# Reordering the attention stage of a graph-attention and mixture-of-experts kernel on eight cores

## The chip, the cores and the metric

The kernel runs on the 8 cores of one Trainium2 chip. Each core takes one of the 8 graphs of the batch, all with the same weights and the same adjacency matrix, and nothing passes between the cores. The metric is the time of one execution on the device in microseconds (us), that of the slowest core. Five engines of a core work side by side, each through its own queue of instructions in the order in which they were written: TensorE (PE) multiplies, VectorE (DVE) and ScalarE (ACT) work elementwise and can read PE's results, GpSimd (POOL) works elementwise on the on-chip memory alone, and SyncE (SP) issues the transfers. An instruction that waits for a semaphore holds up all that is behind it on its engine.

## The reference

Per graph, x is 1024 x 128. The first half is an attention layer on the normalised rows, with 4 heads of 32 and 8 chunks of 128 keys, the softmax being taken within each chunk:

```python
xn = layernorm(x)
q, k, v = xn @ Wq.T + bq, xn @ Wk.T + bk, xn @ Wv.T + bv      # split into 4 heads
scores = clip(q . k / sqrt(32), -10, 10)                        # 1024 x 8 chunks x 128
scores = where(adj == 0, -10, scores)
ctx = sum over chunks of softmax(scores within the chunk) @ v
out = ctx @ Wo.T + bo + xn
x = x + layernorm(out) * gamma + beta
```

The second half is a feed-forward layer of 8 experts on layernorm(x): gate logits, the best 2 of 8, a softmax over these two, and the weighted sum of relu(x @ W1[e] + b1[e]) @ W2[e] + b2[e]. It too is added to x.

## The kernel before

**Attention.** The 1024 queries are split into two chunks of 512. A step g (there are 16, `G`) is one chunk of queries against one chunk of 128 keys, all 4 heads; steps 0 to 7 are the first chunk of queries. In a step PE makes the scores of the heads in two pairs (`scores(g, pair)`), DVE clips each pair and applies the mask with one instruction (`clip`), ACT takes the exponential (`exp`), PE forms the denominators (`sums`, into `pden`) and the products with v (`context`, into `pctx`), ACT makes the reciprocal as an Ln and an Exp (`ln_sums`, `one_over_sums`), DVE multiplies (`normalise`), and POOL adds the result to the running context (`add_context`). Sums and context of a step come two steps later than its scores, normalise and add_context three. The mask is made from adj by DVE, two steps' worth in one instruction (`make_bound`, 8 times).

**The start.** DVE takes the row statistics of x in two halves (`stats1`, `mean_var1`, `norm1`), PE transposes (`turn_x`) and projects. The parts of q and k for the first 512 columns are laid out per head by PE; those for the second 512 go to DRAM and back (`stack_end` on SP): k's are needed from step 4, q's from step 8. POOL splits the expert weights into an upper and a lower part (`weight_parts`: one tensor_scalar and one tensor_tensor for each of 8 pieces, 4 of W1 and 4 of W2). W2 is loaded over W1 in `w_raw`, piece by piece as the W1 pieces have been split, and SP issues these loads after q's round trip.

**Between the halves.** For the first chunk of queries the output projection (`out_project(0)`) comes after step 11's context on PE and waits for POOL's last addition. Then follow `residual` and `stats2` on DVE, rstd and shift on POOL, `norm(res, ...)` on ACT, `scale_and_add` on POOL, `stats3` on DVE, a second rstd and shift, x2's normalisation, its transposes on PE (`turn_x2`), copies on ACT, `gates` on PE, the choice of the experts on DVE (`choose`), and the transpose of the experts' weights (`turn_comb`). All this shares the queues with steps 11 to 15. The second chunk goes the same way inside the feed-forward stage.

**Feed-forward.** 16 rounds (8 experts for each chunk) of `up`, `relu`, `weighted`, `upper_hidden`, `lower_hidden` and `down`. The change does not touch them.

The order on every engine is written out by hand, as a loop over the step i with conditions on i. On DVE normalise stands between the two clips up to step 10 and ahead of both from step 11 (`NORM_FIRST`). Buffers tie the engines together: scores of a pair wait for the clip of that pair one step before, context(g) for normalise(g-2), sums(g) for ln_sums(g-1), normalise(g) for POOL's addition two steps before (except where a chunk of queries begins).

Of the kernel before, what the change touches and what calls it, by code (L numbers as in the profile page):

```python
# [14 lines left out]
P = 128  # L15
# [47 lines left out]
NORM_FIRST = TB + LAG_NORM  # L63
# [11 lines left out]
def build(nc, t):  # L75
    ctx = ExitStack()
    with ctx:
# [42 lines left out]
        shift2, shift3 = (sb(f"shift{n}", [P, TC]) for n in (2, 3))  # L120
# [94 lines left out]
        s_sh2, s_sh3 = sem("s_shift2"), sem("s_shift3")  # L215
# [26 lines left out]
        def _(sp):  # L242
# [59 lines left out]
        def _(pool):  # L302
# [74 lines left out]
            for n in range(W_PIECES):  # L377
                weight_parts(n)

# [18 lines left out]
            for i in range(G + LAG_NORM):  # L398
                if i == 12:
                    rstd_of(mv2[:, :, :], rstd2[:, :], s_mv2, 1, s_eps2, s_r2)  # L400
                    shift_of(mv2, rstd2[:, :], shift2[:, :], s_r2, s_sh2)
                if i == 13:
                    scale_and_add()
                if i == 14:
                    rstd_of(mv3[:, :, :], rstd3[:, :], s_mv3, 1, s_eps3, s_r3)
                    shift_of(mv3, rstd3[:, :], shift3[:, :], s_r3, s_sh3)
                if i >= LAG_NORM:
                    add_context(i - LAG_NORM)
                if i == 2:
                    residual_terms()  # L410
                    pool.tensor_tensor(gate_bias[:, :], row(R_BG, E), row(R_BIAS, E), ALU.add).then_inc(s_gb, 1)
                if i == 4:
                    pick_rows()
                if i in SPLIT_W2:
                    weight_parts(W_PIECES + SPLIT_W2.index(i))
                if i == 15:
                    pool.wait_ge(s_b2, 16)
                    into_parts(b2_raw[:, :], [part[:, :] for part in b2], 2 * W_PIECES)
# [17 lines left out]
        def _(pe):  # L436
# [47 lines left out]
            def sums(g):  # L484

                pe.wait_ge(s_p, 2 * g + 2)
                if g == 0:
                    pe.wait_ge(s_v, 2)
                else:
                    pe.wait_ge(s_ln, g)  # L490
# [4 lines left out]
            def context(g):  # L495
                qc, k = chunk_of(g)
                if g == 0:
                    pe.wait_ge(s_v, 2)
                    pe.wait_ge(s_hi, 3)
                    pe.wait_ge(s_lo, 3)  # L500
# [58 lines left out]
            scores(0, 0)  # L559
            scores(0, 1)  # L560

            project(1, 1, pctx[0])
            scores(1, 0)
            scores(1, 1)
            project_v(0, pctx[1])
            project_v(1, pden)
            project(0, 1, misc)
            for i in range(1, G + LAG_PV):
                if 1 < i < G:
                    scores(i, 0)  # L570
# [10 lines left out]
                if i == 16:  # L581
                    turn_x2(0)

# [78 lines left out]
        def _(act):  # L662
# [89 lines left out]
            exp(0, 0)  # L752
            for i in range(G + LAG_INV):
                if i == 16:
                    norm(x2, xall, rstd3, shift3, s_sh3, s_x2)
                if 0 < i < G:
                    exp(i, 0)
                if i == 13:
                    norm(res, res, rstd2, shift2, s_sh2, s_ctr)
                if i >= LAG_LN:  # L760
                    ln_sums(i - LAG_LN)
                if i < G:
                    exp(i, 1)
                if i == 0:
                    upper_part(1, 1, pctx[0], 3)
# [54 lines left out]
        def _(dve):  # L820
# [185 lines left out]
            mean_var1(0)  # L1006
            stats1(1, 0)
            norm1(0)
            stats1(1, 1)
            mean_var1(1)  # L1010
            make_bound(0)
            norm1(1)
# [9 lines left out]
            make_bound(2)  # L1022
            clip(0, 0)
            clip(0, 1)
# [111 lines left out]
```

## Time and profile before

| | us |
|---|---|
| median of 3 runs (lowest, highest) | 172.24 (172.03, 173.64) |
| profiled execution | 172.17 |
| span of the slowest core, core 4 | 170.3 |
| spans of cores 0, 2, 6 | 169.0, 169.3, 169.1 |
| spans of cores 1, 3, 5, 7 | 166.1, 164.6, 165.8, 166.5 |
| busy on core 4: PE, DVE, ACT, POOL | 138.4, 124.7, 105.0, 81.5 |

The span runs from the first to the last instruction of a core; the execution is 1.9 us longer than the longest of them. A busy share is a mean over stages with different limits, so the rows below are taken from stages. A row of a timeline gives the start and the duration in us, engine and source line, operation, what is written from what, the shape, the number of merged instructions, and in brackets the idle time before and what ended it. A row of the stretches gives the length of the stretch, the busy us and the number of instructions of PE, PE's weight loads, DVE, ACT and POOL, then PE's granted clock as a share of 2.4 GHz, the share of the transfer engines, and GB/s.

### The profile page before, as it was taken

The page shows a single profiled execution, that of the slowest core. Times are in us where ns is not written, and L with a number is a line of the kernel's source. Part 1 is how long each engine was busy: PE and PEld are TensorE (multiplying, and loading weights), DVE is VectorE, ACT ScalarE, POOL GpSimd, SP SyncE. Part 2 cuts the span into 40 slices and gives each one's busy share as a digit, 9 for nine tenths or more (in the row PEclk, how much of TensorE's full clock was granted, in tenths as well). Part 3 has the DMA queues.
Part 4 walks back from the last instruction along what each step waited for, and adds up shares of the span by engine and source line. Part 5 has one row for each costly group of instructions (what it writes and reads, how often), then busy time and mean ns, then how long its engine had stood idle before and what let it go on. Part 6 is the DMA issues. An engine that isn't in the chain of part 4 may idle for free. (4 is left out here: it accounts for less than half of the span.)

```text
span 170.3 us, 2089 instructions; the slowest of 8 cores (164.6 to 170.3 us)
## 1 busy us (share of the span) xinstructions
PE 138.4 (81%) x646; PEld 75.2 (44%) x646; DVE 124.7 (73%) x212; ACT 105.0 (62%) x171; POOL 81.5 (48%) x83
## 2 busy tenths in 40 slices
PE   6439968499977999757956879799199999999992
PEld 6425625122222222312211226578078776778760
DVE  0257796399998885965455639599977985899991
ACT  3123635678859788337727695583664878768751
POOL 7101999000599435150199423266539535244670
PEclk9965999969999999996597899999855999999999
DMA  4699973969600000000000000039200008500001
GB/s 114 131 297 340 331 257 123 243 188 212 220 5 2 4 0 0 0 2 0 0 0 4 0 0 0 5 35 259 80 2 0 0 4 235 195 5 0 0 0 62
DMA packets 6554, 14.28 MB, mean 84 GB/s; under 512 B 752, under 2 KB 1408, under 8 KB 6416
## 3 DMA queue, kind: packets, MB, share of 16 engines
q1 hardware_dynamic: 6256, 13.68, 27.4%
q10 hardware_dynamic: 288, 0.48, 1.5%
q8 instruction: 5, 0.08, 0.3%
q14 instruction: 5, 0.04, 0.1%
HBM read 12.55 MB, written 1.61 MB: 83 GB/s over the span
## 5 line engine op out<-in xcount | busy, mean ns | idle before, releaser
L696 ACT ACTIVATE probs<-clipped 128x1024 f32<-128x1024 f32 x32 | 33.7, 1054 | 26.4 <-DVE clipped L877 26.3
L425 POOL TENSOR_TENSOR hid_lo<-weighted,hid_hi 128x512 fp32r<-128x512 f32 x21 | 29.4, 1413 | 25.3 <-ACT hid_hi L790 25.3
L877 DVE SCALAR_TENSOR_TENSOR clipped<-scores,adj 128x1024 f32<-128x1024 f32 x32 | 38.1, 1214 | 0.3 <-PE scores L480 0.3
L335 POOL TENSOR_TENSOR ctxs<-ctxs,part_ctx 128x512 f32<-128x512 f32 x14 | 17.9, 1278 | 29.4 <-DVE part_ctx L892 29.4
L480 PE MATMUL scores<-stack_q,stack_k 128*128 128x512 f32 x64 | 25.4, 481 | 7.6 <-DVE clipped L877 7.1
L480 PEld LDWEIGHTS scores<-stack_q,stack_k 128*128 128x128 f32 x64 | 10.4, 203 | 35.8 <-DVE clipped L877 20.6
L492 PE MATMUL pden<-probs,ones 128*32 128x512 f32 x128 | 18.8, 659 | 8.1 <-ACT lnden L703 5.2
L782 ACT ACTIVATE relu<-scores,consts 128x512 f32<-128x512 f32 x32 | 20.2, 684 | 7.2 <-PE scores L598 7.1
L504 PE MATMUL pctx<-probs,v 128*32 128x512 f32 x128 | 18.8, 662 | 0.0
L790 ACT ACTIVATE hid_hi<-weighted 128x512 fp32r<-128x512 f32 x32 | 18.4, 632 | 0.1
L892 DVE TENSOR_TENSOR part_ctx<-pctx,rden 128x512 f32<-128x512 f32 x14 | 9.6, 686 | 9.8 <-issue 7.4
L1070 DVE TENSOR_TENSOR weighted<-relu,spread 128x512 f32<-128x512 f32 x24 | 16.3, 727 | 0.2 <-ACT relu L782 0.2
L1078 DVE TENSOR_TENSOR hid_lo<-weighted,hid_hi 128x512 fp32r<-128x512 f32 x11 | 14.0, 1283 | 2.1 <-ACT hid_hi L790 2.0
L598 PE MATMUL scores<-x_hi,w_hi 128*128 128x512 f32 x32 | 13.5, 423 | 0.0
L598 PE MATMUL scores<-x_lo,w_hi 128*128 128x512 f32 x32 | 13.1, 410 | 0.0
L598 PE MATMUL scores<-x_hi,w_lo 128*128 128x512 f32 x32 | 13.1, 410 | 0.0
L631 PE MATMUL pden<-hid_hi,w_hi 128*128 128x512 f32 x32 | 11.5, 442 | 0.0
L634 PE MATMUL pden<-hid_lo,w_hi 128*128 128x512 f32 x32 | 11.1, 420 | 0.1
L340 POOL TENSOR_SCALAR w_hi<-w_raw 128x512 fp32r<-128x512 f32 x8 | 5.8, 730 | 10.2 <-DMA w_raw<-in_w 10.2
L342 POOL TENSOR_TENSOR w_lo<-w_raw,w_hi 128x512 fp32r<-128x512 f32 x8 | 10.3, 1284 | 0.7
L631 PE MATMUL pden<-hid_hi,w_lo 128*128 128x512 f32 x32 | 10.6, 413 | 0.0
L709 ACT ACTIVATE rden<-lnden 128x512 f32<-128x512 f32 x16 | 9.9, 618 | 0.0
(147 smaller groups left out, 199.8 us busy)
## 6 DMA issues: line engine op xcount, KB each, us to landing
adj<-in_adj SPq DMA_DIRECT2D x8, 512.0 KB, 13.8
spread<-comb_rows_dram SPq DMA_DIRECT2D x12, 256.0 KB, 4.9
w_raw<-in_w SPq DMA_DIRECT2D x1, 1024.0 KB, 13.7
stack_k<-qk_parts SPq DMA_DIRECT2D x4, 256.0 KB, 4.1
stack_q<-qk_parts SPq DMA_DIRECT2D x4, 256.0 KB, 5.5
w_raw<-in_w SPq DMA_DIRECT2D x4, 256.0 KB, 7.3
xall<-in_x SPq DMA_DIRECT2D x2, 256.0 KB, 6.1
out_dram<-lnden SPq DMA_DIRECT2D x4, 128.0 KB, 1.8
```

The source lines that it names most:

```text
L335: pool.tensor_tensor(ctxs[qc][:, :], ctxs[qc][:, :], part_ctx[g % 2][:, :], ALU.add).then_inc(s_add, 1)
L425: pool.tensor_tensor(hid[n % HIDS][1][:, k, :], act_m[n % HIDS][:, k, :], hid[n % HIDS][0][:, k, :].bitcast(F32), ALU.subtract).then_inc(( ...
L480: q = pe.matmul(sc[pair][:, i, :], stack[1][:, h, P * k:P * (k + 1)], stack[0][:, h, QC * qc:QC * (qc + 1)], start=True, stop=True)
L492: q = pe.matmul(pden[DH * h:DH * (h + 1), :], ones[:, :], probs[g % 3][:, h, :], start=True, stop=True)
L504: q = pe.matmul(pctx[g % 2][DH * h:DH * (h + 1), :], v[:, k, DH * h:DH * (h + 1)], probs[g % 3][:, h, :], start=True, stop=True)
L598: q = pe.matmul(sc[n % 2][:, k, :], w[:, e, cols], x[:, :], start=(at == 0), stop=(at == 2))
L631: pe.matmul(pden[:, :], w[:, e, P * k:P * (k + 1)], hi[:, k, :], start=False, stop=False)
L696: act.activation(probs[g % 3][:, heads, :], clipped[g % 2][:, heads, :], ACT.Exp, scale=CLIP / HALF)\
L782: act.activation(act_r[n % 2][:, k, :], sc[n % 2][:, k, :], ACT.Relu, bias=b1[:, e * HC + k:e * HC + k + 1]).then_inc(s_relu, 1)
L790: act.activation(hid[n % HIDS][0][:, k, :], act_m[n % HIDS][:, k, :], ACT.Copy).then_inc(s_hh, 1)
L877: dve.scalar_tensor_tensor(out=clipped[g % 2][:, heads, :], in0=sc[pair][:, :, :], scalar=-HALF, in1=bound[:, qc, k, :].unsqueeze(1).to_br ...
L1070: dve.tensor_tensor(act_m[n % HIDS][:, k, :], act_r[n % 2][:, k, :], weight, ALU.mult)\
```

## The change

- PE makes both pairs of scores of a step in a row, and then sums and context; before, they alternated. `gates(0)` comes after the last context.
- DVE does both clips of a step first and normalise after them, in every step. make_bound comes last in its step, from step 1 on; make_bound(2) leaves the start. `norm1(0)` comes ahead of `stats1(1, 0)`. `residual(0)` and `stats2(0)` move from step 11 to step 12, `stats3(0)` from 13 to 15, each between the two clips.
- The projections of v move from the start to steps 1 and 2, that of q's second half to step 4; k's second half stays in step 0, in another bank.
- The second rstd moves from POOL to ACT, and x2's normalisation from ACT (with a shift) to DVE (`norm3`, as for the second chunk).
- SP loads all of adj first and W1 after it. POOL does `residual_terms` first and then one piece of weights in each of the steps 2 to 9, ahead of the step's add_context, `pick_rows` in step 10 (before: 4) and b2 in step 11 (before: 15). Before, W1's pieces came ahead of the loop and W2's in the steps 5, 6, 11 and 14, behind add_context.

```diff
 # SP
-            for i in range(2):
+            for i in range(ADJ_LOADS):
                 load_adj(i)
             sp.dma_start(w_raw[:, :, :], t["w1"]).then_inc(s_w1, 16)
-            for i in range(2, ADJ_LOADS):
-                load_adj(i)
 # POOL
-            for n in range(W_PIECES):
-                weight_parts(n)
             for i in range(G + LAG_NORM):
-                if i == 12:
+                if i == 1:
+                    residual_terms()
+                    pool.tensor_tensor(gate_bias[:, :], row(R_BG, E), row(R_BIAS, E), ALU.add).then_inc(s_gb, 1)
+                if 2 <= i < 2 + W_PIECES:
+                    weight_parts(i - 2)
+                if 6 <= i < 6 + W_PIECES:
+                    weight_parts(W_PIECES + i - 6)
+                if i == 10:
+                    pick_rows()
+                if i == 11:
+                    pool.wait_ge(s_b2, 16)
+                    into_parts(b2_raw[:, :], [part[:, :] for part in b2], 2 * W_PIECES)
+                if i == 13:
                     rstd_of(mv2[:, :, :], rstd2[:, :], s_mv2, 1, s_eps2, s_r2)
                     shift_of(mv2, rstd2[:, :], shift2[:, :], s_r2, s_sh2)
-                if i == 13:
+                if i == 14:
                     scale_and_add()
-                if i == 14:
-                    rstd_of(mv3[:, :, :], rstd3[:, :], s_mv3, 1, s_eps3, s_r3)
-                    shift_of(mv3, rstd3[:, :], shift3[:, :], s_r3, s_sh3)
                 if i >= LAG_NORM:
                     add_context(i - LAG_NORM)
...
 # PE
-            scores(0, 0)
-            scores(0, 1)
-
-            project(1, 1, pctx[0])
-            scores(1, 0)
-            scores(1, 1)
-            project_v(0, pctx[1])
-            project_v(1, pden)
-            project(0, 1, misc)
-            for i in range(1, G + LAG_PV):
-                if 1 < i < G:
+            for i in range(G + LAG_PV):
+                if i < G:
                     scores(i, 0)
+                    scores(i, 1)
+                if i == 0:
+                    project(1, 1, misc)
+                if i == 1:
+                    project_v(0, pctx[1])
+                if i == 2:
+                    project_v(1, pctx[0])
+                if i == 4:
+                    project(0, 1, misc)
                 if i >= LAG_PV:
                     sums(i - LAG_PV)
-                if i == 17:
-                    gates(0)
-                if 1 < i < G:
-                    scores(i, 1)
-                if i >= LAG_PV:
                     context(i - LAG_PV)
                 if i == 11:
                     out_project(0)
                 if i == 16:
                     turn_x2(0)
+            gates(0)
 # ACT
             for i in range(G + LAG_INV):
-                if i == 16:
-                    norm(x2, xall, rstd3, shift3, s_sh3, s_x2)
-                if 0 < i < G:
+                if i == 17:
+                    copy_x2(0)
+                if i < G:
                     exp(i, 0)
+                if i >= LAG_LN:
+                    ln_sums(i - LAG_LN)
+                if i == 2:
+                    copy_v(1, pctx[0], 5)
                 if i == 13:
                     norm(res, res, rstd2, shift2, s_sh2, s_ctr)
-                if i >= LAG_LN:
-                    ln_sums(i - LAG_LN)
                 if i < G:
                     exp(i, 1)
...
                 if i == 1:
                     copy_v(0, pctx[1], 4)
-                    copy_v(1, pden, 5)
+                if i == 4:
                     upper_part(0, 1, misc, 6)
-                if i == 16:
-                    copy_x2(0)
                 if i >= LAG_INV:
                     one_over_sums(i - LAG_INV)
+                if i == 15:
+                    rstd_of(mv3[:, :, :], rstd3[:, :], s_mv3, 1, s_eps3, s_r3)
 # DVE
             mean_var1(0)
+            norm1(0)
             stats1(1, 0)
-            norm1(0)
             stats1(1, 1)
...
-            make_bound(2)
-            clip(0, 0)
-            clip(0, 1)
-            lower_part(1, 1, pctx[0], 3)
-            for i in range(1, G + LAG_NORM):
-                if 2 <= i < ADJ_LOADS - 1:
-                    make_bound(i + 1)
-                if i == 17:
-                    lower_x2()
-                if i >= NORM_FIRST:
-                    normalise(i - LAG_NORM)
-                if i < G:
-                    clip(i, 0)
-                if LAG_NORM <= i < NORM_FIRST:
-                    normalise(i - LAG_NORM)
-                if i == 11:
+            for i in range(G):
+                clip(i, 0)
+                if i == 12:
                     residual(0)
                     stats2(0)
...
-                if i < G:
-                    clip(i, 1)
-                if i == 1:
+                if i == 15:
+                    stats3(0)
+                clip(i, 1)
+                if i == 0:
+                    lower_part(1, 1, misc, 3)
+                if i == 4:
                     lower_part(0, 1, misc, 4)
-                if i == 13:
-                    stats3(0)
+                if i >= LAG_NORM:
+                    normalise(i - LAG_NORM)
+                if 1 <= i < ADJ_LOADS - 1:
+                    make_bound(i + 1)
+            norm3(0)
+            normalise(G - 3)
+            normalise(G - 2)
+            lower_x2()
+            for step in range(BEFORE_EXP):
+                choose(0, step)
+            normalise(G - 1)
+            for step in range(BEFORE_EXP, TOP_STEPS):
+                choose(0, step)
```

## Rows read from the trace of the kernel before

**Rows 1.** Stretches of attention: us, busy us of PE, PEld, DVE, ACT, POOL; granted clock.

```profile
55.15:65.39 10.24, 10.09 (x64) 2.79 (x61) 8.62 (x10) 8.70 (x12) 3.69 (x3) 1.00 0.01 2
70.19:76.81 6.62, 3.53 (x21) 0.94 (x21) 4.85 (x13) 3.12 (x5) 2.80 (x5) 1.00 0.00 1
76.81:83.35 6.54, 5.61 (x20) 1.23 (x20) 4.08 (x4) 4.60 (x7) 0.15 (x1) 0.58 0.00 0
```

**Rows 2.** Timeline of DVE, late steps: start, us, engine, line, operation, tiles, [idle before].

```profile
70.11 0.69 DVE L897 TENSOR_TENSOR res<-misc,xn 128x512 f32<-128x512 f32 x1
...
72.04 1.19 DVE L877 SCALAR_TENSOR_TENSOR clipped<-scores,adj 128x1024 f32<-128x1024 f32 x1
...
79.88 0.69 DVE L892 TENSOR_TENSOR part_ctx<-pctx,rden 128x512 f32<-128x512 f32 x1 [2.00 <-issue]
```

**Rows 3.** Timeline of ACT in the late steps.

```profile
78.23 1.05 ACT L696 ACTIVATE probs<-clipped 128x1024 f32<-128x1024 f32 x1
79.17 0.62 ACT L709 ACTIVATE rden<-lnden 128x512 f32<-128x512 f32 x1
...
82.70 1.63 ACT L715 ACTIVATE res<-res,shift,rstd 128x128 f32<-128x128 f32 x4
```

**Rows 4.** Timeline of PE: out_project, step 12, x2's transposes, experts' weights.

```profile
68.91 1.16 PE L516 MATMUL misc<-consts,ctxs 128*128 128x128 f32 x8
70.19 0.73 PE L480 MATMUL scores<-stack_q,stack_k 128*128 128x512 f32 x2
...
99.64 0.66 PE L523 MATMUL misc<-ident,x 128*128 128x128 f32 x4 [0.98 <-ACT x L715]
...
107.86 0.62 PE L536 MATMUL misc<-ident,comb 128*40 128x128 f32 x4 [1.28 <-DVE comb L989]
```

**Rows 5.** Timeline of ACT at the start: the first rstd.

```profile
7.14 0.21 ACT L671 ACTIVATE rstd<-mv 128x4 f32<-128x4 f32 x1
```

**Rows 6.** Timeline of DVE: norm1, bounds and the first clips.

```profile
9.20 1.10 DVE L837 TENSOR_SCALAR xn<-xall,mv,rstd 128x128 f32<-128x128 f32 x4
...
21.30 1.63 DVE L865 TENSOR_SCALAR adj<-adj 128x1024 f32<-128x1024 int32 x1
22.85 2.34 DVE L877 SCALAR_TENSOR_TENSOR clipped<-scores,adj 128x1024 f32<-128x1024 f32 x2
...
27.57 2.35 DVE L877 SCALAR_TENSOR_TENSOR clipped<-scores,adj 128x1024 f32<-128x1024 f32 x2
...
47.20 2.44 DVE L865 TENSOR_SCALAR adj<-adj 128x1024 f32<-128x1024 int32 x1
```

**Rows 7.** Timeline of SP's queue: the issues of transfers, not the transfers.

```profile
26.89 0.34 SPq L256 DMA_DIRECT2D qk_parts<-k_hi  x1
...
28.95 1.76 SPq L261 DMA_DIRECT2D stack_k<-qk_parts  x4
32.58 0.34 SPq L256 DMA_DIRECT2D qk_parts<-q_hi  x1
...
37.97 4.43 SPq L275 DMA_DIRECT2D w_raw<-in_w  x4
```

**Rows 8.** Transfers into w_raw (W1 once, W2 four times), issue to landing.

```profile
DMA to landing us min/median/max: 6.1/8.3/13.7
```

**Rows 9.** Timeline of POOL: pick, a weight split, rstd and shift, an addition.

```profile
45.96 1.88 POOL L356 TENSOR_TENSOR pick<-ident 16x1024 fp32r<-16x1024 f32 x1 [2.10 <-DMA stack_q<-qk_parts]
...
66.79 0.62 POOL L340 TENSOR_SCALAR w_hi<-w_raw 128x512 fp32r<-128x512 f32 x1
67.50 1.28 POOL L342 TENSOR_TENSOR w_lo<-w_raw,w_hi 128x512 fp32r<-128x512 f32 x1
72.21 0.24 POOL L306 TENSOR_SCALAR mv<-mv 128x4 f32<-128x4 f32 x1 [3.42 <-DVE mv L908]
...
73.94 0.20 POOL L315 TENSOR_TENSOR shift<-shift,rstd 128x4 f32<-128x4 f32 x1
75.70 1.27 POOL L335 TENSOR_TENSOR ctxs<-ctxs,part_ctx 128x512 f32<-128x512 f32 x1 [1.55 <-DVE part_ctx L892]
```

More of the change, by code:

```diff
@@ L119, in build @@
         rstd2, rstd3 = (sb(f"rstd{n}", [P, TC]) for n in (2, 3))
-        shift2, shift3 = (sb(f"shift{n}", [P, TC]) for n in (2, 3))
+        shift2 = sb("shift2", [P, TC])
         x2 = sb("x2", [P, TC, D])
@@ L214, in build @@
         s_st2, s_mv2, s_eps2, s_r2 = (sem(f"s_{n}") for n in ("stats2", "mean_var2", "var_eps2", "rstd2"))
-        s_sh2, s_sh3 = sem("s_shift2"), sem("s_shift3")
+        s_sh2 = sem("s_shift2")
         s_ctr, s_gm, s_x1 = sem("s_centred"), sem("s_times_gamma"), sem("s_x1")
@@ L398, in _ @@
             for i in range(G + LAG_NORM):
-                if i == 12:
+                if i == 1:
[11 more added lines that the diff above has]
+                if i == 13:
                     rstd_of(mv2[:, :, :], rstd2[:, :], s_mv2, 1, s_eps2, s_r2)
                     shift_of(mv2, rstd2[:, :], shift2[:, :], s_r2, s_sh2)
-                if i == 13:
+                if i == 14:
                     scale_and_add()
-                if i == 14:
-                    rstd_of(mv3[:, :, :], rstd3[:, :], s_mv3, 1, s_eps3, s_r3)
-                    shift_of(mv3, rstd3[:, :], shift3[:, :], s_r3, s_sh3)
                 if i >= LAG_NORM:
                     add_context(i - LAG_NORM)
[L409 to L418, printed above, removed]
             def lower_hidden(n, k):
@@ L486, in sums @@
                 pe.wait_ge(s_p, 2 * g + 2)
-                if g == 0:
-                    pe.wait_ge(s_v, 2)
-                else:
+                if g > 0:
                     pe.wait_ge(s_ln, g)
@@ L764, in _ @@
                 if i == 0:
-                    upper_part(1, 1, pctx[0], 3)
+                    upper_part(1, 1, misc, 3)
                 if i == 1:
                     copy_v(0, pctx[1], 4)
-                    copy_v(1, pden, 5)
+                if i == 4:
                     upper_part(0, 1, misc, 6)
-                if i == 16:
-                    copy_x2(0)
                 if i >= LAG_INV:
                     one_over_sums(i - LAG_INV)
+                if i == 15:
+                    rstd_of(mv3[:, :, :], rstd3[:, :], s_mv3, 1, s_eps3, s_r3)
             exp_difference(0)
@@ L1006, in _ @@
             mean_var1(0)
+            norm1(0)
             stats1(1, 0)
-            norm1(0)
             stats1(1, 1)
             mean_var1(1)
+            norm1(1)
             make_bound(0)
-            norm1(1)
             make_bound(1)
@@ L1021, in _ @@
                     copy_stack(which, h)
-            make_bound(2)
-            clip(0, 0)
-            clip(0, 1)
-            lower_part(1, 1, pctx[0], 3)
-            for i in range(1, G + LAG_NORM):
-                if 2 <= i < ADJ_LOADS - 1:
-                    make_bound(i + 1)
-                if i == 17:
-                    lower_x2()
-                if i >= NORM_FIRST:
-                    normalise(i - LAG_NORM)
-                if i < G:
-                    clip(i, 0)
-                if LAG_NORM <= i < NORM_FIRST:
-                    normalise(i - LAG_NORM)
-                if i == 11:
+            for i in range(G):
+                clip(i, 0)
+                if i == 12:
                     residual(0)
                     stats2(0)
-                if i == 17:
-                    for step in range(AFTER_EXP):
-                        choose(0, step)
-                if i == 18:
-                    for step in range(AFTER_EXP, TOP_STEPS):
-                        choose(0, step)
-                if i < G:
-                    clip(i, 1)
-                if i == 1:
-                    lower_part(0, 1, misc, 4)
-                if i == 13:
-                    stats3(0)
+                if i == 15:
[4 more added lines that the diff above has]
+                if i == 4:
+                    lower_part(0, 1, misc, 4)
+                if i >= LAG_NORM:
[11 more added lines that the diff above has]
+                choose(0, step)
             def weighted(n, k):
```

4 lines of the change are left out of this document (removed).

## The prediction, made before the changed kernel ran

> **What bounds the kernel now.** I went from the slices of the page to the stretches of the attention stage, and from there to the queues of VectorE (DVE), ScalarE (ACT), TensorE (PE) and GpSimd (POOL). All rows are of the slowest core. In the stretch from 55.15 us PE is busy 10.09 of 10.24 us and makes three steps: 3.41 us a step, bound by PE. From 70.19 us a step takes 6.62 and 6.54 us with hardly more work in it [rows 1]. Those late steps run in a ring: normalise stands ahead of both clips, the clips feed the two exp, one_over_sums comes behind them on ACT, and normalise waits for it. The row at 79.88 us shows it: DVE sat idle for 2.00 us and resumed as one_over_sums ended at 79.17 + 0.62 = 79.79 us [rows 2, 3]. Chunk 0's way to the FFN lies in the same queues: the attention output projection starts at 68.91 us, the first scores of step 12 at 70.19, x2 is transposed at 99.64 and the weights of the experts at 107.86 [rows 4]. So 29.45 us go from step 12 to x2's transposes, where four steps bound by PE would need 13.6. What follows 107.86 us is left alone by the change; I carry it over unshifted in itself.
>
> **The start.** norm1(0) no longer stands behind stats1(1, 0), so it starts when its rstd is there, at 7.14 + 0.21 = 7.35 us, not at 9.20 [rows 5, 6]: -1.8. make_bound(2) no longer stands ahead of clip(0, 0): it took 1.63 us at 21.30 and the clip began 1.55 later [rows 6]. clip(0, 0) moves from 22.85 to 19.5 us. (Bounds for the start: 0 if a load holds it, -3.4.)
>
> **From there to the second half of q.** clip(1, 0) comes 27.57 - 22.85 = 4.72 us after clip(0, 0) [rows 6], as now, since exp, upper_part and lower_part of k still lie between: 24.2. clip(2, 0) follows after two clips (2.35) and make_bound(2), which now sits in the loop. Alone that takes about 0.7 us, an estimate from its 1.63 less the wait; it meets POOL's weight splits, so I give it 1.63 again: 28.2. In step 2 project_v and copy_v stand ahead of context(0): one clip (1.19), one exp (1.05), two 512-column ACT operations (0.55 each, near the 0.62 of one_over_sums) and PE's quarter step (1.0) later, scores(3, 0) can start: 32.5, its clip 33.3 [rows 2, 3]. Step 3 costs DVE two clips, a normalise (0.69) and a bound, 3.7: clip(4, 0) at 37.0. project(0, 1) has moved to step 4 and upper_part waits behind both exp and an Ln: 1.2 + 1.05 + 0.55 + 1.05 + 0.7 = 4.55. **q_hi is ready at 41.5**, where it was at 32.6 [rows 7]. So a transfer that had 9 us of slack becomes urgent. DVE sits behind lower_part for it; clip(5, 0) comes at 43.5, steps 5 to 7 cost DVE 3.7 each, and scores(8, 0) is due at 52.
>
> **DMA and POOL, the new wait.** SP issues W2's first piece behind q's round trip. From q_hi's issue to it were 37.97 - 32.58 = 5.4 us; for k, undisturbed, 30.7 - 26.9 = 3.8 to the end of its issues [rows 7]. W2 landed 6.1 to 8.3 us after its issue, by the least and the median of these loads [rows 8]. That puts W2's first piece at 51.4 to 55.2; I take 52.4, nearer k's row, because k's loads are long over by then. q's own second half, issued just before, is due about when scores(8, 0) is: no cost, up to 2 us if late, and then inside the next wait. POOL now has weight_parts ahead of add_context in every step, so from that landing on it does four pieces (66.79 to 68.78: 1.99 each), five additions (1.27) and pick (1.88) [rows 9]: 16.2 us, to 68.6. out_project(0) waits for the last of these additions, and PE gets there at 52 + 4 x 3.41 = 65.6. **PE waits 3.0 us**, with all of step 12 queued behind it. The new scores(12, 0): 68.6 + 1.28 = 69.9, against 70.19. All that was won before is gone here; bounds 66.9 (POOL in time) to 72.7. normalise(5) to (7) also wait for POOL's additions, but POOL's 3.26 a step is no slower than PE's.
>
> **From step 12 on.** Let s be the start of scores(12, 0). clip(12, 0) ends at s + 1.95; residual and stats2 take 72.04 - 70.11 = 1.93, clip(12, 1) 1.19, normalise(9) 0.6 [rows 2]: s + 5.6. POOL adds (1.27) and makes rstd and shift, 72.21 to 74.14, 1.93 [rows 9]: s + 8.8. ACT's norm takes 1.63 [rows 3]: s + 10.4, and exp(13, 1) is queued behind it; with one_over_sums s + 12.0. POOL's scale_and_add (two operations of 1.27) ends at s + 13.0. DVE comes from normalise(11) at s + 12.7, does clip(15, 0), then stats3 (1.24, residual's 0.69 taken off 1.93) and clip(15, 1): s + 16.3. exp, one_over_sums and the small Ln and Exp of rstd3 that moved to ACT (0.55): s + 18.5. norm3 on DVE (1.10, as norm1's row): x2's transposes at s + 19.7, where they were at s + 29.45 [rows 4, 6]. From there to the experts' weights were 8.22 us; gates now comes behind context(15), +0.75. Turned at s + 28.7 = 98.6, against 107.86 [rows 4]: **-9.3**.
>
> **PE's clock.** At 76.81 us the granted clock fell: 0.58 on average in that stretch, part at 2.4 and part at 1.2 GHz, after a stretch in which PE was busy 3.53 of 6.62 us [rows 1]. The wait at out_project looks the same. Cost: nothing if the clock stays, +6 if it halves for two steps of 3.41 and nothing hides it. The steps after s are set by ACT and DVE with some 2 us to spare, so I take +1.
>
> Costed at nothing: W1 loaded behind adj (POOL idles from its third piece until normalise(1), which covers it), residual_terms ahead of the splits (POOL was free), b2 and the bank of project(1, 1). If that cover fails, it adds to POOL's 16.2.
>
> **Sum.** -9.3 + 1.0 = -8.3. The profiled run took 172.17 us, span 170.3, the median of the runs is 172.24: **164 us**, 161.5 to 166.5 if the parts hold.
>
> **Rivals.**
> - **POOL is in time** (W2 lands by 49.4): no wait at out_project, -3, clock kept: 160. Against: the least of rows 7 and 8 is 51.4. Chance 0.14.
> - **The shared port.** make_bound at 47.20 us took 2.44, at 21.30 1.63 [rows 6], with POOL running throughout; alone about 0.7. Six bounds now stand in steps with splits and additions. I count one wait of 0.94; five more of 0.94 to 1.75 make 4.7 to 8.7, of which the wait at out_project hides 3. So +1.7 to +5.7, likeliest 167. For it: both rows. Against: POOL idles while it waits for normalise(1) and for W2, and a bound right behind normalise starts before the addition that normalise releases. Chance 0.15. The Trainium skill (SBUF — State Buffer, section Who interferes with whom) says that the pair of ports is an exclusive lock and that whoever comes second blocks fully; both rows agree, and by that rule alone every bound that meets POOL would pay.
> - **PE at half clock through all late steps:** a step then takes 2 x 3.36 = 6.7 us (10.09 / 3 doubled), four take 26.8 where now they take 6.6 each. Nothing is won: 171.5. Against: 0.58 is the mean of one stretch, right behind one at 1.00, and even there PE did its step's work in 6.54 us. Chance 0.09.
> - **Slower: W2 lands late.** Place: POOL's sixth step, where weight_parts waits for W2's first piece ahead of add_context(3); out_project and with it everything else follows the landing us for us. At 60.7 the whole gain is eaten, from 62.4 on the kernel is over 1% slower (some 176). That needs 21 us from q_hi's issue to the landing where rows give 10 to 14. Chance 0.05.
> - The change is the order of queues; that it doesn't do what it says would show as late steps of 6.6 us again, and is in the third case.
>
> **Chances and range.** Forecast 0.57. Faster by over 1%: 0.57 + 0.14 + 0.15 and a third of the third case, 0.88; within 1% (about what this measurement can tell from no change) 0.07; slower 0.05. The range, 159 to 169.5, takes in the first two rivals and the bounds of the clock and of W2's landing; it leaves out the half clock and the late W2.
>
> **What would show it.** PE's timeline: turn_x(0) at about 8.5 us; a gap of some 3 us ahead of out_project(0), ended by POOL's addition, and scores(12, 0) near 70; from there some 20 us to x2's transposes and four steps without the ring of 6.6; experts' weights near 98.5; the same 62.4 us behind it. The forecast is wrong if POOL ends its additions more than 2 us from 68.6, if a bound in steps 1 to 6 takes over 1 us more than once, if PE's clock is low for more than two steps, or if the FFN doesn't take its 62.4 us again.

## The result, and the profile after

The changed kernel took **164.19 us** (median of 4 runs, 163.4 to 164.58) beside 172.6 us (172.03 to 173.64) for the kernel before on the same chip: a ratio of 0.952, 95% interval 0.947 to 0.956. The profiled execution took 164.58 us; its slowest core is now core 3, span 162.8, and the spans of the others lie between 158.3 and 162.0. Of the ten runs of ring_back below, the comparison keeps the two fastest, 168.19 and 170.33 us, because the other eight (171.37 to 172.4) are over 1.5% slower than the fastest and count as slow executions, so ring_back's time is the least certain one here.

The timeline of PE on core 3 of the kernel after (start, duration, line, tiles, idle time before and what ended it) answers to [rows 4]:

```profile
64.51 1.04 PE L493 MATMUL pctx<-probs,v 128*32 128x512 f32 x8
69.45 1.74 PE L505 MATMUL misc<-consts,ctxs 128*128 128x128 f32 x8 [3.90 <-POOL ctxs L332]
70.84 2.05 PE L473 MATMUL scores<-stack_q,stack_k 128*128 128x512 f32 x4
...
79.00 1.19 PE L473 MATMUL scores<-stack_q,stack_k 128*128 128x512 f32 x4
...
91.03 0.66 PE L512 MATMUL misc<-ident,x 128*128 128x128 f32 x4 [1.07 <-DVE x L921]
...
98.95 0.61 PE L525 MATMUL misc<-ident,comb 128*40 128x128 f32 x4 [1.51 <-DVE comb L975]
```

Step 12 begins at 70.84, hardly other than the 70.19 of before. From it to x2's transposes are 20.2 us in place of 29.45: this is where the gain was made. That distance is 19.98 to 20.20 us on all eight cores (29.45 to 29.59 before), while the start of step 12 differs from core to core, 68.3 to 70.8 us here and 64.6 to 70.2 before. In front of step 12 stands a new wait, 3.90 us at the output projection. The four matmuls of scores right behind the wait took 2.05 us, those at 79.00 took 1.19: PE came out of the wait at the lower of its two clocks. The stretches of the same core (length, then busy us of PE, PE's loads, DVE, ACT, POOL, then the granted clock) answer to [rows 1]:

```profile
56.50:65.50 9.00, 8.94 (x59) 2.63 (x58) 8.23 (x9) 8.19 (x12) 8.75 (x10) 1.00 0.00 0
65.50:69.40 3.90, 0.05 (x4) 0.00 (x0) 1.23 (x2) 2.54 (x4) 3.90 (x4) 1.00 0.00 0
69.45:76.00 6.55, 6.12 (x30) 3.27 (x30) 3.75 (x11) 1.54 (x2) 0.57 (x2) 0.74 0.00 1
76.00:82.50 6.50, 6.01 (x40) 2.28 (x41) 6.23 (x7) 5.17 (x9) 4.53 (x7) 1.00 0.01 3
82.50:91.00 8.50, 4.54 (x35) 1.19 (x34) 5.83 (x17) 8.41 (x14) 4.77 (x4) 1.00 0.00 0
```

While PE waits (65.50 to 69.40), POOL is busy all of the time. The mean clock right behind is 0.74, then 1.00 again. Where POOL's work came from is seen in its own timeline and SP's:

```profile
45.95 1.86 SPq L272 DMA_DIRECT2D w_raw<-in_w  x4
...
53.36 0.62 POOL L337 TENSOR_SCALAR w_hi<-w_raw 128x512 fp32r<-128x512 f32 x1 [4.54 <-DMA w_raw<-in_w]
...
66.20 1.88 POOL L353 TENSOR_TENSOR pick<-ident 16x1024 fp32r<-16x1024 f32 x1
68.05 1.25 POOL L332 TENSOR_TENSOR ctxs<-ctxs,part_ctx 128x512 f32<-128x512 f32 x1
```

W2 is issued 8 us later than in [rows 7], POOL stands idle for it until 53.36, and from there works without a gap until its last addition ends at 69.30.

### The profile page after: what moved, and what is told of

It is laid out like the page before. It is cut to its first block, busy times and chain, and to the rows that moved or that the text cites. A ratio compares the mean times of both kernels' runs of the same rounds, so it can differ in the third digit from the quotient of the medians.

```text
span 162.8 us, 2084 instructions; the slowest of 8 cores (158.3 to 162.8 us)
## 1 busy us (share of the span) xinstructions
PE 130.3 (80%) x646; PEld 76.5 (47%) x646; DVE 123.5 (76%) x216; ACT 103.9 (64%) x169; POOL 81.1 (50%) x79
## 4 chain that ended last, share of the span: by engine, by line
PE 34%; DVE 24%; issue 12%; POOL 10%; ACT 9%; DMA 9%; SPq 0%; ACTq 0%; DVEq 0%; POOLq 0%
PE scores L583 8%; PE pden L616 5%; POOL ctxs L332 5%; DMA w_raw<-in_w 5%; DVE clipped L863 4%; ACT probs L681 3%; PE pden L619 3%; DMA xall<-in_x 3%; DVE weighted L1051 3%; PE scores L473 2%; POOL w_lo L339 2%; PE pden L483 2%; DVE xall L912 2%; PE pctx L493 2%; DVE x L921 2%
## 5 line engine op out<-in xcount | busy, mean ns | idle before, releaser
L681 ACT ACTIVATE probs<-clipped 128x1024 f32<-128x1024 f32 x32 | 33.7, 1054 | 19.1 <-DVE clipped L863 18.8
L332 POOL TENSOR_TENSOR ctxs<-ctxs,part_ctx 128x512 f32<-128x512 f32 x14 | 19.2, 1369 | 24.5 <-DVE part_ctx L878 24.4
L473 PE MATMUL scores<-stack_q,stack_k 128*128 128x512 f32 x64 | 23.4, 468 | 5.6 <-DVE clipped L863 5.1
L768 ACT ACTIVATE relu<-scores,consts 128x512 f32<-128x512 f32 x32 | 20.2, 684 | 5.3 <-PE scores L583 5.3
L473 PEld LDWEIGHTS scores<-stack_q,stack_k 128*128 128x128 f32 x64 | 11.2, 205 | 21.2 <-DVE clipped L863 17.6
L483 PE MATMUL pden<-probs,ones 128*32 128x512 f32 x128 | 17.8, 630 | 2.9 <-ACT lnden L688 2.9
L493 PE MATMUL pctx<-probs,v 128*32 128x512 f32 x128 | 16.8, 594 | 2.6 <-ACT v L673 2.0
L616 PE MATMUL pden<-hid_hi,w_hi 128*128 128x512 f32 x32 | 11.3, 438 | 0.0
L493 PEld LDWEIGHTS pctx<-probs,v 128*32 128x32 f32 x128 | 4.1, 112 | 13.3 <-issue 7.7
```

Of the source, the lines that this page charges most:

```text
L332: pool.tensor_tensor(ctxs[qc][:, :], ctxs[qc][:, :], part_ctx[g % 2][:, :], ALU.add).then_inc(s_add, 1)
L473: q = pe.matmul(sc[pair][:, i, :], stack[1][:, h, P * k:P * (k + 1)], stack[0][:, h, QC * qc:QC * (qc + 1)], start=True, stop=True)
L483: q = pe.matmul(pden[DH * h:DH * (h + 1), :], ones[:, :], probs[g % 3][:, h, :], start=True, stop=True)
L493: q = pe.matmul(pctx[g % 2][DH * h:DH * (h + 1), :], v[:, k, DH * h:DH * (h + 1)], probs[g % 3][:, h, :], start=True, stop=True)
L616: pe.matmul(pden[:, :], w[:, e, P * k:P * (k + 1)], hi[:, k, :], start=False, stop=False)
L681: act.activation(probs[g % 3][:, heads, :], clipped[g % 2][:, heads, :], ACT.Exp, scale=CLIP / HALF)\
```

## The experiments

All runs were timed in turn with the kernel before. Differences below are of the ratios to it, times 172.4 us; each ratio is good to 0.5 to 1%. The last column is of the slowest core of the profiled execution; most other cores agree within 0.2 us, and ring_off_before spreads most, from 23.8 to 25.8.

| run | base | ratio to the kernel before (95%) | against its base, us | step 12 to x2's transposes, us |
|---|---|---|---|---|
| after | before | 0.952 (0.947 to 0.956) | -8.3 | 20.2 |
| w2_behind | after | 0.924 (0.916 to 0.932) | -4.8 | 19.7 |
| q_step2 | after | 0.918 (0.912 to 0.925) | -5.7 | 19.7 |
| both | after | 0.913 (0.906 to 0.920) | -6.7 | 19.7 |
| w2_late | after | 0.962 (0.957 to 0.967) | +1.8 | 20.2 |
| start_back | after | 0.966 (0.960 to 0.971) | +2.4 | 20.2 |
| x2_norm_back | after | 0.949 (0.944 to 0.955) | -0.4 | 20.1 |
| stats3_back | after | 0.983 (0.975 to 0.990) | +5.3 | 24.4 |
| ring_back | after | 0.983 (0.975 to 0.991) | +5.4 | 26.1 |
| ring_off_before | before | 0.968 (0.961 to 0.975) | -5.5 | 25.1 |
| ring_stats_off | before | 0.960 (0.952 to 0.968) | -7.0 | 22.0 |
| norm_dve | q_step2 | 0.918 (0.914 to 0.922) | 0 | 20.3 |
| norm_early | q_step2 | 0.914 (0.906 to 0.922) | -0.8 | 19.1 |

### Is the new wait POOL's, and what is it worth?

w2_behind takes two of W2's four pieces, pick and b2 out of the way of the additions:

```diff
-                if 6 <= i < 6 + W_PIECES:
-                    weight_parts(W_PIECES + i - 6)
-                if i == 10:
-                    pick_rows()
...
                 if i >= LAG_NORM:
                     add_context(i - LAG_NORM)
+                if i in (7, 8):
+                    weight_parts(W_PIECES + i - 7)
+                if i == 11:    # pieces 2 and 3, pick_rows, b2
...
```

> The changed kernel with two of W2's pieces behind POOL's additions of steps 7 and 8, and the other two, pick and b2 behind the last addition that out_project(0) waits for. Theory (POOL's queue sets out_project, and all behind it follows): the wait of 3.9 us at out_project falls under 0.5 us, scores(12, 0) comes at about 67.3 instead of 70.8 us, time 160.7 us (-3.5). Rival (the late steps are bound by something else, or POOL's moved pieces collide with the additions and rstd of step 12): scores(12, 0) comes earlier but x2's transposes stay within 1 us of 91, time 163.5 to 164.5.

q_step2 goes to the other end, where W2 is late because q is:

```diff
-                if i == 4:
+                if i == 2:
+                    pe.wait_ge(s_lo, 3)
                     project(0, 1, misc)      # upper_part on ACT, lower_part on DVE likewise
```

> The changed kernel with q's second half projected in step 2 instead of step 4, nothing else. Theory (q's projection was moved too late: W2's loads stand behind q's round trip, and the late landing makes POOL late): q_hi ready near 33 instead of 42, W2 landed before POOL has finished W1, POOL starts W2 near 47 to 49, no wait at out_project, and the 2 us in which DVE waits for q_hi in step 4 are gone too: 158.5 to 160 us. Rival 1 (POOL's amount of work between step 4 and out_project is too much in any case): the wait stays above 2.5 us, time 163 to 164. Rival 2 (step 2 has no room): clip(3, 0) comes over 1.5 us later and the gain is halved, 162.

both has the two edits together.

> The kernel after, with both cures of the wait at the output projection: q's second half in step 2, and W2's splits behind the additions. Theory (both take away the same wait, and PE then bounds the steps): no more than either alone, 157 to 158.5 us. Rival (each cures a wait of its own): the gains of 5.8 and 6.2 us add up, 152 to 153.

The first took 158.44 us (158.23 to 160.51), the second 157.96 (157.09 to 158.75), both together 158.06 (156.35 to 159.63). Either edit alone gained more than was expected of it (160.7 us, and 158.5 to 160). PE's timeline of w2_behind (core 7), and then of q_step2 (core 2) with its POOL:

```profile
66.25 1.17 PE L474 MATMUL scores<-stack_q,stack_k 128*128 128x512 f32 x4
...
85.97 0.66 PE L513 MATMUL misc<-ident,x 128*128 128x128 f32 x4 [0.55 <-DVE x L922]
...
93.89 0.62 PE L526 MATMUL misc<-ident,comb 128*40 128x128 f32 x4 [1.51 <-DVE comb L976]
```

```profile
64.32 1.13 PE L505 MATMUL misc<-consts,ctxs 128*128 128x128 f32 x8 [0.19 <-POOL ctxs L332]
65.20 1.17 PE L473 MATMUL scores<-stack_q,stack_k 128*128 128x512 f32 x4
...
47.73 0.61 POOL L337 TENSOR_SCALAR w_hi<-w_raw 128x512 fp32r<-128x512 f32 x1
48.43 1.28 POOL L339 TENSOR_TENSOR w_lo<-w_raw,w_hi 128x512 fp32r<-128x512 f32 x1
```

In the one, scores of step 12 follow without a wait; in the other POOL begins W2's first piece at 47.73 us without standing idle for it, and PE waits 0.19 us. With the wait goes the lower clock (1.17 us for the same four matmuls). The wait of 3.9, 0.5 us in the slower output projection (1.39 to step 12 against 0.91) and 0.5 in steps 12 to 15 (20.2 against 19.7) make 4.9; w2_behind gave 4.8. The theory of POOL's queue stands; what its 3.5 us had left out is mostly the lower clock (0.5 twice). Of q_step2's second rival only the sign came: clip(3, 0) stood 15.67 us behind clip(0, 0) on its slowest core, against 14.05 in the kernel after, but clip(5, 0) was 1.7 us earlier again, as the wait for q_hi is gone from step 4. Together the two edits are no better than either alone within the intervals, so they do cure one and the same wait. Each of the three beats both given kernels by far.

### Does everything follow W2's landing?

w2_late loads W2's first piece twice and POOL waits for the second; start_back undoes the two edits of the start.

```diff
+                for again in range(2 if i == 0 else 1):
+                    if again:
+                        sp.wait_ge(s_w2[0], 16)
                     sp.dma_start(w_raw[...], t["w2"][...]).then_inc(s_w2[i], 16)
```

> The kernel after, with W2's first piece loaded twice, the second time once the first has landed; POOL waits for the second, and the other three pieces are issued behind it. Theory (the output projection follows W2's landing us for us, as the prediction's slower rival has it): the landing that POOL waits for comes 2 to 3.5 us later, the output projection and the end by as much: 166.2 to 168 us, with PE's wait at the output projection at 6 to 7.5 us. Rival (the wait is POOL's own work, the port's delays among it, and a later landing is hidden by POOL's slack): 164.2 within 1 us.

```diff
-            norm1(0)
             stats1(1, 0)
+            norm1(0)
...
+            make_bound(2)
             for i in range(G):
                 clip(i, 0)
...
-                if 1 <= i < ADJ_LOADS - 1:
+                if 2 <= i < ADJ_LOADS - 1:
                     make_bound(i + 1)
```

> The kernel after, with the two edits of the start undone: norm1(0) behind stats1(1, 0) again and make_bound(2) ahead of clip(0, 0) again. Theory (what is won at the start is not hidden, but goes on to q's second half, W2's landing, the output projection and the end): clip(0, 0) comes 2.5 to 3.4 us later, W2's landing and the output projection too, and the run takes 166.5 to 167.7 us. Rival (the start's gain is swallowed by a later wait, such as POOL's additions or W2): clip(0, 0) is later by as much, but the output projection starts where it did, and the run stays at 164.2 within 0.8 us.

w2_late took 166.14 us (165.41 to 166.4), just under the theory's range, start_back 166.96 (165.69 to 167.05), inside it. POOL, DVE and PE on the slowest core of w2_late (core 4):

```profile
55.67 0.62 POOL L340 TENSOR_SCALAR w_hi<-w_raw 128x512 fp32r<-128x512 f32 x1 [7.12 <-DMA w_raw<-in_w]
...
59.02 0.69 DVE L881 TENSOR_TENSOR part_ctx<-pctx,rden 128x512 f32<-128x512 f32 x1 [3.03 <-POOL ctxs L335]
...
71.70 2.04 PE L508 MATMUL misc<-consts,ctxs 128*128 128x128 f32 x8 [3.89 <-POOL ctxs L335]
```

From the landing to the output projection were 16.03 us here, 16.09 in the kernel after, and in start_back (core 7, 56.03 to 72.10) 16.07; on the eight cores of the kernel after it is 16.06 to 16.13. The landing sets the output projection us for us. One expectation missed: the wait at the output projection should have grown with the landing and is 3.89 again. normalise waits for POOL's addition two steps before, so POOL's lateness holds up DVE, and by it PE, already in the steps ahead: the row at 59.02 us shows DVE waiting 3.03 us for it, where the longest such wait of core 3 of the kernel after was 0.48. Only POOL's last stretch shows as PE's wait. In the kernel after itself, that wait is 3.88 to 3.91 us on the six cores on which DVE waited for POOL in these steps, and 3.13 and 3.36 on the two on which it did not. In start_back, make_bound(2) took 1.89 us at the start and clip(0, 0) came at 21.39 on core 7 against 18.98 on that core of the kernel after; the loss went through to the end.

### Where do the 9 us of the late steps come from?

ring_back puts normalise ahead of both clips again from step 11; ring_off_before is the kernel before with normalise behind both clips from there.

```diff
             for i in range(G):
+                if i >= TB + LAG_NORM:
+                    normalise(i - LAG_NORM)
                 clip(i, 0)
...
-                if i >= LAG_NORM:
+                if LAG_NORM <= i < TB + LAG_NORM:
                     normalise(i - LAG_NORM)
```

> The changed kernel with normalise ahead of both clips from step 11 on, as before the change, nothing else. Theory (the ring normalise, clip, exp, Ln, exp, reciprocal, normalise made the late steps slow): steps 12 to 15 take about 5 us each, x2's transposes come some 5 us later, 169 us (+5). Rival (the way through the second layernorm, with its waits between four engines, sets steps 12 to 15 with or without the ring): +1.5 at most, 165.5.

> The kernel before with normalise behind both clips from step 11 to 15, nothing else: that one part alone. Theory (the ring is the larger part of the gain): late steps fall from 6.6 to about 4.5 us, 166 to 168 us against 172.5. Rival (the places at which norm, rstd, scale_and_add and stats3 stand in the queues hold the late steps, since ACT's norm and POOL's operations wait for each other): over 170.5.

Both came out as the ring would have it, at about 169.5 us (0.983 x 172.4; the median of all ten runs is 171.77) and at 166.4 us (165.9 to 167.59). But ring_off_before leaves 25.1 us from step 12 to x2's transposes, so taking the ring out of the kernel before wins 4.4 of the 9.3. DVE's timeline there (core 5) shows the next piece:

```profile
78.45 0.68 DVE L892 TENSOR_TENSOR part_ctx<-pctx,rden 128x512 f32<-128x512 f32 x1
82.03 0.87 DVE L904 BATCH_NORM_STATS2 st<-xall 128x6 f32<-128x128 f32 x4 [2.89 <-POOL xall L325]
```

DVE stands still at stats3 for POOL's scale_and_add, with the clips of step 14 behind it. A row of the kernel before has the same (core 4):

```profile
87.07 0.87 DVE L904 BATCH_NORM_STATS2 st<-xall 128x6 f32<-128x128 f32 x4 [4.18 <-POOL xall L325]
```

So two runs move stats3 alone: ring_stats_off is ring_off_before with it in step 15, stats3_back is the kernel after with it in step 13.

```diff
+                if i == 15:          # stats3_back: the reverse
+                    stats3(0)
                 clip(i, 1)
...
-                if i == 13:
-                    stats3(0)
```

> The kernel before with two parts of the change in its late steps and nothing else: normalise behind both clips from step 11 (as in ring_off_before, 166.4 us), and stats3(0) in step 15 between the clips in place of step 13 behind them (POOL's rstd3 and shift3 a step later with it). Theory (besides the ring, what made the late steps long is DVE standing still at stats3 for POOL's scale_and_add: 2.89 us in ring_off_before, and PE's half clock behind it): from step 12 to x2's transposes 20.5 to 22 us in place of 25.1, the run at 162 to 163.5 us. Rival (the rest of the difference is the order of PE's scores or POOL's weight splits in steps 11 and 14): 24 to 25 us again, 165.5 or more.

> The kernel after with stats3(0) in step 13 again, behind that step's clips and normalise, and nothing else. Theory (DVE then stands still for scale_and_add with the clips of steps 14 and 15 behind it): DVE idle for 3 to 5 us ahead of stats3, x2's transposes 23 to 25 us after step 12 in place of 20.2, the run at 167 to 169 us. Rival (stats3 is done sooner, x2's chain ends sooner, and the two make up for each other): 164.2 within 0.8 us.

stats3_back took 168.97 us (168.47 to 170.82), all as the theory has it. DVE and PE on core 3:

```profile
84.95 0.87 DVE L890 BATCH_NORM_STATS2 st<-xall 128x6 f32<-128x128 f32 x4 [4.93 <-POOL xall L322]
...
87.40 2.35 PE L473 MATMUL scores<-stack_q,stack_k 128*128 128x512 f32 x4 [5.22 <-DVE clipped L863]
```

DVE's 4.93 us become 5.22 of PE, and PE comes back at the lower clock (2.35 for four matmuls; the granted clock is 0.50 from 87 to 90 us). ring_stats_off gained its 3.1 us up to x2's transposes (22.0) but took 165.62 us (165.25 to 167.27), not 162 to 163.5; by its time alone it would speak for the rival. PE behind x2's transposes (core 7):

```profile
91.93 0.66 PE L523 MATMUL misc<-ident,x 128*128 128x128 f32 x4 [1.91 <-ACT x L715]
...
95.63 1.94 PE L504 MATMUL pctx<-probs,v 128*32 128x512 f32 x8
97.49 0.80 PE L598 MATMUL scores<-x_hi,w_hi 128*128 128x512 f32 x1
...
101.63 0.60 PE L536 MATMUL misc<-ident,comb 128*40 128x128 f32 x4
```

The eight matmuls at 95.63 took 1.94 us where the kernel before needed 1.07 for them: PE, which had waited ahead of x2, is at the lower clock (0.50 in that stretch), the first layers of the FFN that stand ahead of the transposes of the experts' weights last longer, and these come 9.7 us after x2's, not 8.2. Of the 3.1 us, 1.5 were given back there. Taken out of the kernel before in this order, the 9.3 us between step 12 and x2's transposes are 4.4 for the ring, 3.1 for stats3 and 1.8 for the rest. Put back singly into the kernel after, the ring costs 5.9 there and stats3 4.2, more than 9.3 together: the two overlap, and the shares hold for this order only. What makes up the rest stays open, but for one part that the next run takes out.

### Is x2's chain what ends the late steps?

x2_norm_back undoes another part of that rest, the new places of rstd3 and of x2's normalisation.

```diff
+                if i == 15:          # POOL; rstd_of(mv3) on ACT and norm3(0) on DVE go
+                    rstd_of(mv3[:, :, :], rstd3[:, :], s_mv3, 1, s_eps3, s_r3)
+                    shift_of(mv3, rstd3[:, :], shift3[:, :], s_r3, s_sh3)
...
+                if i == 16:          # ACT
+                    norm(x2, xall, rstd3, shift3, s_sh3, s_x2)
```

> The kernel after, with the second normalisation's end as in the kernel before: rstd3 and shift3 on POOL and the normalisation on ACT, in place of rstd3 on ACT and norm3 on DVE. Theory (x2's transposes stand at the end of the chain residual, stats2, norm, scale_and_add, stats3, rstd3, normalisation, which is longer than PE's four steps): 1.93 instead of 0.55 us for rstd and shift and 1.63 instead of 1.10 for the normalisation, some 1.9 us more from step 12 to x2's transposes, 165.5 to 166.7 us. Rival (PE's steps end behind this chain and hide it): 164.2 within 0.8 us.

It took 164.03 us (163.38 to 164.29): the theory fell. POOL and ACT (core 4) say why:

```profile
89.75 0.20 POOL L312 TENSOR_TENSOR shift<-shift,rstd 128x4 f32<-128x4 f32 x1
...
90.04 0.61 ACT L697 ACTIVATE rden<-lnden 128x512 f32<-128x512 f32 x1
90.56 1.63 ACT L703 ACTIVATE x<-xall,shift,rstd 128x128 f32<-128x128 f32 x4
```

POOL's rstd and shift end at 89.95 us, while ACT is still busy with the steps until 90.6; ACT's 1.63 then stand against 0.5 of rstd3 and 1.12 of norm3. Nothing is won or lost by the place.

That looked like ACT's queue, so I took its first norm away, on top of q_step2: norm_dve does it on DVE behind normalise(10), norm_early also does each step of the chain sooner.

```diff
-                if i == 13:          # ACT
-                    norm(res, res, rstd2, shift2, s_sh2, s_ctr)
+                if i == 13:          # DVE: 4 tensor_scalars, (res - mean) * rstd2
+                    norm_res()
```

> The kernel of q_step2 (q's second half in step 2, no wait at the output projection), with the second normalisation's middle taken off ACT: shift2 and ACT's norm of res go, and DVE subtracts and scales in one operation for each of four tiles behind normalise(10), as norm3 does it. Theory (from step 12 on ACT's queue bounds: its norm of 1.65 us and the wait of 0.7 ahead of it stand in every later step's way, which is why it did not matter in x2_norm_back where rstd3 and the last normalisation are done): x2's transposes come 1.5 to 2.4 us sooner after step 12 than the 19.7 of q_step2, and the run takes 155.5 to 156.5 us. Rival (DVE, with 1.1 us more in the same steps, becomes the bound, or the wait for POOL's rstd only changes its engine): 19.7 us again within 0.5, 157.5 to 158.5.

> As norm_dve, and the same chain one step earlier: rstd2 on POOL ahead of the addition of step 12, the normalisation ahead of clip(13, 1), scale_and_add in step 13, stats3 in step 14, rstd3 on ACT in step 14 and norm3 ahead of clip(15, 1). Theory (ACT's queue bounds and x2's chain stands in it by its order alone): x2's transposes some 15.5 to 17.5 us after step 12 in place of 19.7, the run at 154 to 156 us. Rival (each wait that is moved ahead of a clip stops DVE and with it scores and exp, so the steps get longer by what the chain gains): no better than norm_dve, 156 or more.

They took 158.69 us (158.12 to 158.88) and 158.06 (157.19 to 159.02) where q_step2 took 157.96: this theory fell too. In norm_dve (DVE, POOL and ACT of core 1) the moved work met POOL:

```profile
72.51 2.21 DVE L881 TENSOR_SCALAR res<-res,mv,rstd 128x128 f32<-128x128 f32 x4
...
72.59 1.28 POOL L332 TENSOR_TENSOR ctxs<-ctxs,part_ctx 128x512 f32<-128x512 f32 x1
...
75.89 1.06 ACT L681 ACTIVATE probs<-clipped 128x1024 f32<-128x1024 f32 x1 [2.07 <-DVE clipped L861]
```

What ACT no longer does, it now waits for. In norm_early the DVE operation took 1.17 us and x2's normalisation began 15.2 us after step 12, not 18.5 as in q_step2, but DVE then has hardly a gap, and its clips hold PE up three times (0.70 to 1.47 us). On core 3 x2 was ready at 79.55 us, and its transposes begin at 82.32, behind PE's other matmuls and without a wait. What stays open is whether another split over the engines gives less than 19 us; the three tried ones give 19.1 to 20.3.

## Why the prediction was right, and where it was not

- **The total**: 164 forecast, 164.19 measured; the profiled run was to be 172.17 - 8.3 = 163.9 and was 164.58.
- **The start** held: clip(0, 0) forecast 19.5, found 19.63; q_hi's issue 41.5, found 42.09. That the first agrees to 0.1 us is partly luck, as it lies between 17.64 and 19.63 on the eight cores. start_back shows that the 2.4 us were real and passed on, as the path ran through q_hi and W2.
- **DMA and POOL** held: landing 52.4, found 53.36; POOL's work behind it 16.2, found 15.9; PE at the output projection at 65.6, found 65.55; its wait 3.0, found 3.90; scores(12, 0) 69.9, found 70.84. The 0.9 is the landing: q_hi came 0.6 late, and the transfer took 7.4 us from SP's issue, inside its bounds. One step of the reasoning failed: the wait was worked out as the difference of two times, POOL's and PE's, as if PE came to the output projection at its own pace. w2_late shows that PE is held back with POOL, and that a later landing leaves the wait at 3.9.
- **From step 12 on**: s + 19.7, found s + 20.2, of which 0.5 is the clock. Right as a sum of steps; but the opening named one cause, the ring, and the runs show two, the ring (4.4 of the 9.3) and DVE's wait at stats3 (3.1, a row of 4.18 us that I had not read). And of the steps named there, rstd3 on ACT and norm3 on DVE are worth nothing by themselves.
- **x2's transposes to the experts' weights**: 8.97 forecast, 7.92 found: a mis-sized term. I added 0.75 for gates, and the gates' sums reached DVE only 0.44 later. I also overlooked that choose met additions of POOL: two of its operations were prolonged in the kernel before (1.50 us, where 0.43 was found in the kernel after, and 0.83 against 0.19), and one in the kernel after (1.05 against 0.18). From choose's first operation to the transpose it took 5.13 us before and 4.39 after. The rows of the kernel before (core 4), then of the kernel after (core 3):

```profile
102.95 1.50 DVE L963 TENSOR_TENSOR x<-logit 128x256 f32<-128x256 f32 x1
...
106.53 0.83 DVE L985 TENSOR_TENSOR comb<-chosen,top 128x32 f32<-128x32 f32 x1
```

```profile
94.79 0.43 DVE L949 TENSOR_TENSOR x<-logit 128x256 f32<-128x256 f32 x1
...
96.74 1.05 DVE L961 SCALAR_TENSOR_TENSOR chosen<-rank,chosen 128x32 f32<-128x32 f32 x1
```

- **The clock**: +1 forecast; 1.0 by the profile (0.5 twice) and 0.9 by w2_behind (its 4.8 less the wait of 3.9). That is the slowest core; from the output projection to x2's transposes the eight cores of the kernel after took 20.9 to 21.9 us against 20.6 in w2_behind, so 0.3 to 1.3.
- **The FFN** failed its test: 62.4 us carried over, 63.85 found on core 3. Cores that do the same work differ by as much, and the clock differs with it, see the last section. The two misses, -1.05 and +1.4, nearly cancel; the close total owes something to that.
- **The rivals.** The shared port: the six bounds took 1.47, 0.78, 0.68, 0.68, 0.85 and 0.68 us, some 1.1 us more than alone (0.68). The first, which the sum had at 0.94, cost 0.79; the other five, for which I had feared 4.7 to 8.7, cost 0.3, as they mostly fell into POOL's gaps. PE at the lower clock through all late steps: only the first one was. The slower rival's mechanism was the true one (us for us with the landing), 21 us from q_hi's issue were needed and 11.3 came. POOL in time did not happen, but q_step2 and w2_behind bring that case about, and gave 158 where 160 was forecast.

## What to carry to other kernels

When a producer is moved later, follow what is queued behind its transfer to the engine that needs both: q's projection cost nothing by itself, but W2 and POOL's additions stood behind it, and 4.9 us of the gain were left there. When a stage is too long for its work, read every idle row of the engine that feeds the others: two waits in DVE's queue made most of the 9 us, and the first alone gave only part. And a wait's length tells little about how late its releaser is if other waits have already dragged the waiting engine along.

## What the runs showed of the hardware that was not expected

**PE's clock makes cores differ in the same work.** Both core 1 and core 3 of the kernel after waited 3.8 us for the second chunk's x2. The stretches of core 3, then of core 1:

```profile
112.00:120.00 8.00, 5.20 (x23) 4.53 (x24) 7.01 (x11) 5.65 (x11) 5.23 (x4) 0.79 0.01 3
120.00:127.00 7.00, 4.63 (x20) 3.39 (x18) 6.86 (x11) 4.09 (x8) 5.51 (x5) 1.00 0.00 0
127.00:133.00 6.00, 5.48 (x19) 4.43 (x20) 4.24 (x8) 4.41 (x8) 1.50 (x2) 0.72 0.01 3
```

```profile
112.00:120.00 8.00, 6.15 (x22) 5.24 (x23) 6.96 (x12) 4.97 (x10) 5.68 (x5) 0.67 0.00 1
120.00:127.00 7.00, 6.13 (x26) 4.68 (x25) 6.78 (x13) 3.83 (x7) 4.42 (x4) 0.89 0.00 0
127.00:133.00 6.00, 6.00 (x26) 4.44 (x25) 4.54 (x8) 5.86 (x11) 2.58 (x2) 1.00 0.27 89
```

Core 3 got its clock back sooner, ran out of work sooner, waited 2.88 us for the experts' weights and came out of that at the lower clock a second time; core 1 was slow for longer, waited 0.87 there and kept its clock. From the first experts' weights to the end core 3 took 63.85 us, core 1 62.1. On the cores of the kernel before the same stage took 62.1 to 63.9, so this spread is no work of the change. Of the sixteen cores of both kernels, six took 63.7 to 63.9 us, and all six had waited 2.4 us or more for the second chunk's experts' weights; nine that took 62.1 to 62.6 had waited 0.9 at most, and one, core 0 of the kernel before, waited 2.43, kept its clock and took 62.15. That the clock makes the difference is read from these rows only: no run here moved it at will.

**DVE beside POOL.** The operation x_lo of DVE, 128x512 with both inputs in the on-chip memory, took 0.69 us on all cores of the kernel after and 1.60 on all cores of x2_norm_back, where it began 0.2 us behind an addition of POOL (core 4):

```profile
94.20 1.27 POOL L332 TENSOR_TENSOR ctxs<-ctxs,part_ctx 128x512 f32<-128x512 f32 x1 [1.41 <-DVE part_ctx L881]
...
94.42 1.60 DVE L933 TENSOR_TENSOR x_lo<-x2s,x_hi 128x512 fp32r<-128x512 f32 x1 [0.30 <-ACT x_hi L714]
```

It ended 0.55 us after POOL did. The clips, whose scores come from PE, took 1.2 us beside a busy POOL as without it. The Trainium skill (SBUF — State Buffer, section Who interferes with whom) says that a DVE instruction with two such inputs contends with a POOL instruction that reads there, and one with at most one does not outside DVE's two-port modes; these times agree with both.
